# Copying a head's stacked operands chunk by chunk, in 30 DMAs instead of 12, in an eight-core causal attention kernel

## The chip, the cores and the metric

The kernel runs on the 8 cores of one Trainium2 chip, each doing its own share of the work, without any exchange between them. The metric is the device time of the slowest core in microseconds (us). Lower is better.

## The reference, cut to what matters

An input `x` of 2048 places with 128 features goes through one causal attention layer of 16 heads with 64 features each, and then through 6 windowed attention and feed-forward layers. The change touches only the first part:

```
h = layernorm(x) * (1 + ca) + sa
q, k = rope(h @ Wq), rope(h @ Wk)        # 16 heads of 64, rotary position
sim = q @ k.T * 64**-0.5                 # per head, causal mask
out = softmax(sim) @ v                   # then @ Wo, gated, added to x
```

Each core needs its own 256 places of the final output. With the halo that the 6 windowed layers need, that makes 460 query columns against all 2048 keys, in every one of the 16 heads.

## The kernel before, in words

The 16 heads are worked in 4 groups of 4 (`GROUP`). The keys come in 4 chunks of 512 places (`NCH`, `CH`). For each group, q and k are projected chunk by chunk: 4 key chunks, numbered 0 to 3, and one chunk of queries, numbered 4 (`NCH`). A chunk goes through TensorE (L497), VectorE and GpSimd (rotary position, L642, L649, L334, L335), ScalarE (L411, `round_high`) and VectorE again (L656, `split`). The last two cut it into a rounded high part and the low rest. The semaphore `high_ready` counts the first and `low_ready` the second, one per chunk. The high parts of the keys are kept in `shared_a`, the low parts in `shared_b`, and both parts of the queries in `shared_c`. In them a group's four heads lie at rows 32*j to 32*j+31, once for each half `f` of the 64 features.

TensorE wants one head's operands stacked over 128 rows: `kx` holds high keys over low keys, `qx` high queries twice, `km` high keys and `qm` low queries. There are three sets of them (`BUFFERS`), so head n uses set n % 3. SyncE (SP) fills a set by DMAs inside the on-chip memory: 12 for each head, 6 of 256 KB (`kx`, `kx`, `km`, for two halves) and 6 of 64 KB (`qx`, `qx`, `qm`). It starts them when all 5 chunks of the group are there, and, from head 3 on, when head n-3 has made its last scores. SP works through its DMAs strictly in the order of the code.

For each head TensorE first makes maxima over the keys (`maxima`, L521: eight steps, of which VectorE reduces each, L661), then 16 scores blocks (L546, L547), each followed by an exponential on ScalarE (L423), sums over the keys on VectorE (L686) and GpSimd (L349), and the product with the values (`weigh`, L565). The sum of a head is closed on VectorE (L694) and spread by TensorE (L571). Every maxima step of a head and its first scores wait for all of the head's DMAs (`wait_stacked`).

The order on every engine is one list, `STEPS1`. Group 0 is projected ahead of all heads, in the order of `ORDER1`: queries, then key chunks 3, 0, 1, 2. The heads follow. The next group is projected in the middle of the current one, during its second and third head (`PROJECT_AT`), keys first, queries last. The maxima of head n+1 stand among the steps of head n (`MAX_AT`). When head n is the last of its group, the first of them stands behind its sixth scores block and the step `den` (L571) of the head before. So head 4's first maxima step stands early in head 3, a few steps after group 1's queries were split.

Of the kernel before, what the change touches and what calls it, by code (L numbers as in the profile page):

```python
# [10 lines left out]
F32 = mybir.dt.float32  # L11
# [11 lines left out]
DH = 64  # L23
INNER = HEADS * DH
CH = 512
NCH = N // CH
# [18 lines left out]
GROUP = 4  # L45
GROUPS = HEADS // GROUP
HALF = DH // 2
BUFFERS = 3
FIRST_DMAS = 4
STACK_DMAS = 8  # L50
AHEAD = 2
PT_BUFFERS = 6
MAXW = 2 * CH
# [10 lines left out]
ORDER1 = [NCH] + XN_ORDER  # L64
# [71 lines left out]
CHUNKS = NCH + 1  # L136
# [22 lines left out]
def load_first(sp, io, keep):  # L159
    sp.dma_start(keep["edge"][:], io["edge"]).then_inc(keep["tables_in"], 16)  # L160
    sp.dma_start(keep["pairones"][:], io["pairones"]).then_inc(keep["tables_in"], 16)
    for k in range(4):
        sp.dma_start(keep["shared_c"][:, k, :], io["rope2"][k]).then_inc(keep["tables_in"], 16)
    load_qk(sp, io, keep, 0)


def causal_attention(nc, io, keep):

    with ExitStack() as ctx:
        def sb(name, shape, dt=F32):  # L170
            return ctx.enter_context(nc.sbuf_tensor(name, shape, dt))

        def sem(name):
            return ctx.enter_context(nc.semaphore(name))
# [17 lines left out]
        kx = [sb(f"kx{b}", [P, N], F32R) for b in range(BUFFERS)]  # L192
        km = [sb(f"km{b}", [DH + 2, N], F32R) for b in range(BUFFERS)]
        qx = [sb(f"qx{b}", [P, CH], F32R) for b in range(BUFFERS)]
        qm = [sb(f"qm{b}", [DH + 2, CH], F32R) for b in range(BUFFERS)]

        khigh, klow = (keep[k][:].rearrange("p (f n) -> p f n", f=2).bitcast(F32R) for k in ("shared_a", "shared_b"))
        qhigh, qlow = (keep["shared_c"][:, 2 * i:2 * i + 2, :].bitcast(F32R) for i in range(2))
# [34 lines left out]

        emptied = {k: sem(f"emptied_{k}") for k in SLOT_KINDS}
        roped_ready, half_ready, high_ready, low_ready = sem("roped_ready"), sem("half_ready"), sem("high_ready"), sem("low_ready")
        heads_in, stack_in = ([sem(f"{n}{b}") for b in range(BUFFERS)] for n in ("heads_in", "stack_in"))
        scores_full, pt_ready, pt_used = sem("scores_full"), sem("pt_ready"), sem("pt_used")
        summed = {True: sem("summed_v"), False: sem("summed_g")}
        totals, rden_ready, ots_ready, max_ready, logs_ready = (
# [10 lines left out]
                kind = SLOT_STEPS[n - 2][0]  # L250
                engine.wait_ge(emptied[kind], count_through(kind, n - 2))

        def wait_heads(engine, n):
            engine.wait_ge(heads_in[n % BUFFERS], 16 * FIRST_DMAS * (n // BUFFERS + 1))

        def wait_stacked(engine, n):
            wait_heads(engine, n)
            engine.wait_ge(stack_in[n % BUFFERS], 16 * STACK_DMAS * (n // BUFFERS + 1))

        def centre_bank(e):  # L260
            return ps[:, (6, 7, 4, 3)[e % 4], :]
# [4 lines left out]
        def chunk(c):  # L266

            return slice((NCH - 1) * CH, N) if c == NCH else slice(c * CH, (c + 1) * CH)

        def turn_of(g, c):  # L270

            return CHUNKS * g + (ORDER1.index(c) if g == 0 else c)
# [4 lines left out]
        @block.sync  # L277
        def _(sp):
            sp.dma_start(ident[:], io["ident"]).then_inc(ident_in, 16)
            sp.dma_start(ccol[:, 0:1], io["c"].rearrange("a p -> p a")).then_inc(small_in, 16)  # L280
            first, *rest = [c for ln, c in ENTRY1 if not ln]
            sp.dma_start(xraw[first], io["xT"][:, chunk(first)]).then_inc(x_in[first], 16)
            sp.dma_start(wmod, io["wmod"]).then_inc(small_in, 16)
            for c in rest:
                sp.dma_start(xraw[c], io["xT"][:, chunk(c)]).then_inc(x_in[c], 16)
            sp.dma_start(cols[:, 0:1], io["gamma"].rearrange("(p a) -> p a", a=1)).then_inc(small_in, 16)
            sp.dma_start(cols[:, 1:2], io["beta"].rearrange("(p a) -> p a", a=1)).then_inc(small_in, 16)
            sp.dma_start(wqk[:, 0], io["wqk"][:, 0]).then_inc(weights_in[0], 16)
            for c in XN_ORDER:
                sp.dma_start(cosT[:, c * CH:(c + 1) * CH], io["rope1"][0][:, c * CH:(c + 1) * CH]).then_inc(rope_in[c], 16)  # L290
                sp.dma_start(sinT[:, c * CH:(c + 1) * CH], io["rope1"][1][:, c * CH:(c + 1) * CH]).then_inc(rope_in[c], 16)
                if c == first:
                    sp.dma_start(wv[:], io["wv"]).then_inc(wv_in, 16)
                    sp.dma_start(padrows, io["pads"]).then_inc(pads_in, 16)
            sp.dma_start(masks[:], io["masks"].rearrange("a p k -> p a k")).then_inc(const_in, 16)
            sp.dma_start(wqk[:, 1], io["wqk"][:, 1]).then_inc(weights_in[1], 16)
            sp.dma_start(wo[:], io["wo"]).then_inc(wo_in, 16)
            for n in range(HEADS):
                g, j = divmod(n, GROUP)
                b, rows = n % BUFFERS, slice(HALF * j, HALF * j + HALF)  # L300

                sp.wait_ge(high_ready, CHUNKS * (g + 1))
                if n >= BUFFERS:
                    sp.wait_ge(scores_full, KB * (n - BUFFERS + 1))
                for f in range(2):

                    for dst, src in ((kx, khigh), (qx, qhigh)):
                        sp.dma_start(dst[b][HALF * f:HALF * f + HALF, :].bitcast(F32), src[rows, f, :].bitcast(F32))\
                            .then_inc(heads_in[b], 16)

                sp.wait_ge(low_ready, CHUNKS * (g + 1))
                for f in range(2):
                    for dst, r0, src in ((kx, DH, klow), (km, 0, khigh), (qx, DH, qhigh), (qm, 0, qlow)):
                        sp.dma_start(dst[b][r0 + HALF * f:r0 + HALF * f + HALF, :].bitcast(F32), src[rows, f, :].bitcast(F32))\
                            .then_inc(stack_in[b], 16)
                if j == 0 and g + 2 < GROUPS:

                    sp.dma_start(wqk[:, g % 2], io["wqk"][:, g + 2]).then_inc(weights_in[g + 2], 16)


            for n in range(HEADS - BUFFERS, HEADS):
                wait_stacked(sp, n)
            load_first(sp, io, keep)
# [41 lines left out]
        def _(act):  # L365
# [37 lines left out]
            def round_high(g, c):  # L403
                high, _, at = split_tiles(c)
                act.wait_ge(roped_ready, turn_of(g, c) + 1)
                if g == 0:
                    act.wait_ge(half_ready, turn_of(g, c) + 1)
                if g and c == 0:
                    for n in range(GROUP * g - BUFFERS, GROUP * g):
                        wait_stacked(act, n)  # L410
                nc.scalar.activation(high[:, :, at], roped[:, turn_of(g, c) % 2], ACT.Copy).then_inc(high_ready, 1)  # L411
# [1064 lines left out]
def program(nc, io):  # L1476
    with ExitStack() as ctx:
        keep = {
            "ident": ctx.enter_context(nc.sbuf_tensor("ident", [P, P], F32)),
            "gates": ctx.enter_context(nc.sbuf_tensor("gates", [P, 4], F32)),  # L1480
            "x1T": ctx.enter_context(nc.sbuf_tensor("x1T", [P, CH], F32)),
            "shared_a": ctx.enter_context(nc.sbuf_tensor("shared_a", [P, 2 * N], F32)),
            "shared_b": ctx.enter_context(nc.sbuf_tensor("shared_b", [P, 2 * N], F32)),
            "shared_c": ctx.enter_context(nc.sbuf_tensor("shared_c", [P, 4, CH], F32)),
            "qkcols": ctx.enter_context(nc.sbuf_tensor("qkcols", [P, 2, 4], F32)),
            "pairones": ctx.enter_context(nc.sbuf_tensor("pairones", [P, P], F32)),
            "edge": ctx.enter_context(nc.sbuf_tensor("edge", [P, 1], F32)),
            "ps": ctx.enter_context(nc.psum_tensor("ps", [P, 8, CH], F32)),
            "qk_in": [ctx.enter_context(nc.semaphore(f"qk_in{u}")) for u in range(2)],
            "tables_in": ctx.enter_context(nc.semaphore("tables_in")),  # L1490
        }
        causal_attention(nc, io, keep)
        windowed_layers(nc, io, keep)
        write_out(nc, io, keep)
# [107 lines left out]
```

## Time and profile before

| what | value |
|---|---|
| median of 3 runs | 1235.03 us (1234.34 to 1237.63) |
| the profiled execution's own time | 1234.67 us |
| its span, slowest core (core 1) | 1232.9 us |
| the other cores' spans | 1227.4 to 1232.7 us |
| busy shares of the span: PE, DVE, ACT, POOL | 81%, 66%, 48%, 37% |
| share of the DMA queue q1 in the time of 16 DMA engines | 21.2% |

PE is TensorE, DVE is VectorE, ACT is ScalarE, POOL is GpSimd, SPq is SyncE's queue of DMA issues. The profile lists each engine's instructions with start and duration; in brackets stands how long the engine had been idle before one, and what the profile believes released it. "issue" there means that it found no releaser. PE's ends are modelled, since matmuls overlap. The attention takes about the first 560 us of the span, the windowed layers the rest.

### The profile page before, as it was taken

To read this page: it belongs to the slowest core of one execution; us is meant where nothing else is said; L and a number is where in the kernel's file an instruction comes from. 1 tells how busy PE (TensorE), PEld (TensorE's weight loads), DVE (VectorE), ACT (ScalarE), POOL (GpSimd) and SP (SyncE) were. 2 spreads that over 40 slices of the span, in tenths; PEclk is the share of its full clock that TensorE was granted. 3 is DMA by queue.
4 is the path that set the end of the run, shared out by engine and by line. 5 is a ranking of instruction groups with operands and counts; after the bars stand their busy time and mean duration, and the time that the engine had idled before them with its cause. 6 is when DMAs were issued, how large, how long until landed. Compare 5 with 4: busy or idle time off the path is not lost. (4 is left out here: it accounts for less than half of the span.)

```text
span 1232.9 us, 17702 instructions; the slowest of 8 cores (1227.4 to 1232.9 us)
## 1 busy us (share of the span) xinstructions
PE 995.0 (81%) x5604; PEld 666.7 (54%) x5604; DVE 814.0 (66%) x1418; ACT 595.7 (48%) x1256; POOL 461.1 (37%) x466
## 2 busy tenths in 40 slices
PE   6649868988798878996788889788888888887875
PEld 2325435544354445543465767566666666675753
DVE  2846764577457844653686888888877867864572
ACT  3414323333233333443565677576666576664552
POOL 1205662547336543553333234233332332321230
PEclk9959888989899979997999999999999899977895
DMA  7084035301532063604200004004003002200000
GB/s 190 1 176 89 1 65 123 66 12 26 111 66 55 1 129 64 169 1 118 62 1 1 1 1 121 1 2 120 2 1 94 28 1 57 65 1 1 1 1 5
DMA packets 28122, 62.52 MB, mean 51 GB/s; under 512 B 6432, under 2 KB 15870, under 8 KB 23294
## 3 DMA queue, kind: packets, MB, share of 16 engines
q1 hardware_dynamic: 28032, 61.40, 21.2%
q8 instruction: 47, 0.77, 0.3%
q14 instruction: 43, 0.35, 0.1%
HBM read 29.79 MB, written 0.13 MB: 24 GB/s over the span
## 5 line engine op out<-in xcount | busy, mean ns | idle before, releaser
L423 ACT ACTIVATE pt<-ps 128x460 f32<-128x460 f32 (+3 forms) x256 | 129.1, 521 | 294.8 <-PE ps L547 249.1
L349 POOL TENSOR_TENSOR keysum<-pt,keysum 128x460 f32<-128x460 f32 (+3 forms) x160 | 182.1, 1138 | 131.0 <-ACT pt L423 118.1
L661 DVE TENSOR_REDUCE mpart<-ps 128x1 f32<-128x1024 f32 (+3 forms) x128 | 140.8, 1118 | 131.2 <-PE ps L521 105.0
L1092 POOL TENSOR_TENSOR rot<-parts 128x192 f32<-128x192 f32 (+6 forms) x192 | 113.4, 594 | 248.7 <-DVE qk L1358 124.2
L1349 DVE SCALAR_TENSOR_TENSOR parts<-ps,qkcols,shared_c 128x224 f32<-128x224 f32 (+12 forms) x384 | 140.4, 411 | 93.0 <-ACT square L1116 79.3
L1100 POOL TENSOR_TENSOR probs<-probs,rden_l 96x1024 f32<-96x1024 f32 (+4 forms) x50 | 86.7, 1735 | 179.1 <-DVE rden_l L1380 179.1
L546 PE MATMUL ps<-qx,kx 128*128 128x460 f32 (+3 forms) x256 | 118.5, 463 | 31.5 <-DVE qm L672 30.1
L1201 PE MATMUL ps<-xa,shared_b 128*128 128x224 f32 (+12 forms) x384 | 109.3, 369 | 37.9 <-DVE parts L1349 18.7
L565 PE MATMUL ps<-pt,vv 128*64 128x460 f32 (+3 forms) x512 | 117.4, 569 | 0.0
L521 PE MATMUL ps<-kx,qx 128*128 128x512 f32 (+3 forms) x256 | 85.5, 420 | 38.4 <-issue 14.0
L1208 PE MATMUL ps<-square,pairones 128*128 128x224 f32 (+12 forms) x384 | 103.3, 354 | 2.6 <-DVEq L1392 1.3
L546 PEld LDWEIGHTS ps<-qx,kx 128*128 128x128 f32 x256 | 53.1, 207 | 91.7 <-issue 76.4
L1201 PE MATMUL ps<-xa,shared_a 128*128 128x224 f32 (+12 forms) x384 | 102.3, 351 | 0.0
L1201 PEld LDWEIGHTS ps<-xa,shared_b 128*128 128x128 f32 x384 | 69.5, 207 | 56.3 <-DVE parts L1349 30.8
L547 PE MATMUL ps<-qm,km 66*128 66x460 f32 (+3 forms) x256 | 97.8, 382 | 0.0
L1129 ACT ACTIVATE rnorm<-logs,lncols 128x192 f32<-128x192 f32 (+6 forms) x192 | 87.2, 454 | 9.0 <-DVE qk L1358 2.9
L1358 DVE SCALAR_TENSOR_TENSOR qk<-rnorm,rot 128x192 f32<-128x192 f32 (+6 forms) x192 | 82.4, 450 | 4.5 <-ACT rnorm L1129 3.0
L1116 ACT ACTIVATE square<-ps 128x192 f32<-128x192 f32 (+6 forms) x192 | 61.3, 319 | 49.3 <-PE ps L1201 47.6
L1124 ACT ACTIVATE logs<-ps,lncols 128x192 f32<-128x192 f32 (+6 forms) x192 | 80.0, 417 | 6.8 <-PE ps L1208 3.9
L1208 PEld LDWEIGHTS ps<-square,pairones 128*128 128x128 f32 x384 | 69.6, 203 | 21.1 <-issue 12.8
L521 PEld LDWEIGHTS ps<-kx,qx 128*128 128x128 f32 x256 | 48.3, 204 | 56.0 <-issue 52.5
L1201 PEld LDWEIGHTS ps<-xa,shared_a 128*128 128x128 f32 x384 | 74.5, 209 | 1.5
(148 smaller groups left out, 1760.8 us busy)
## 6 DMA issues: line engine op xcount, KB each, us to landing
kx<-shared_a SPq DMA_DIRECT2D x32, 256.0 KB, 3.4
kx<-shared_b SPq DMA_DIRECT2D x32, 256.0 KB, 3.6
km<-shared_a SPq DMA_DIRECT2D x32, 256.0 KB, 3.9
shared_b<-in_Wqkv SPq DMA_DIRECT2D x6, 1024.0 KB, 6.7
shared_a<-in_turned SPq DMA_DIRECT2D x6, 1024.0 KB, 10.2
qx<-shared_c SPq DMA_DIRECT2D x64, 64.0 KB, 3.4
wv_l<-in_Wqkv SPq DMA_DIRECT2D x6, 512.0 KB, 10.9
wo_l<-in_Wo SPq DMA_DIRECT2D x6, 512.0 KB, 13.7
```

What stands on the lines that cost most here:

```text
L349: nc.gpsimd.tensor_tensor(out, new, old, ALU.mult if first else ALU.add).then_inc(summed[False], 1)
L423: nc.scalar.activation(pt[:, (KB * n + kb) % PT_BUFFERS, q], score_bank(x)[:, q], ACT.Exp, scale=DH ** -0.5).then_inc(pt_ready, 1)
L521: mm = nc.tensor.matmul(slot(n)[:, c0 - k0:c1 - k0], qx[u][:, i * P:(i + 1) * P], kx[u][:, c0:c1], start=True, stop=c1 < keys)
L546: nc.tensor.matmul(bank[:, q0:CH], kx[u][:, keys], qx[u][:, q0:CH], start=True, stop=False)
L547: mm = nc.tensor.matmul(bank[:, q0:CH], km[u][:, keys], qm[u][:, q0:CH], start=False, stop=not own)
L565: nc.tensor.matmul(out_bank(h)[DH * half:DH * half + DH, q], vv[:, b, h % GROUP, :], pt[:, (KB * h + b) % PT_BUFFERS, q], start=b < 2, sto ...
L661: nc.vector.tensor_reduce(mpart[:, h % 2, i, k:k + 1], slot(n)[:, 0:k1 - k0], AX.X, ALU.max)\
L1092: nc.gpsimd.tensor_tensor(rot[:, tile_no(p, i) % TILE_BUFFERS, 0:cols], parts[:, t % TILE_BUFFERS, 0, 0:cols], parts[:, t % TILE_BUFFERS, ...
L1129: nc.scalar.activation(rnorm[:, tile_no(p, i) % TILE_BUFFERS, 0:cols], logs[:, 0:cols], ACT.Exp, scale=-0.5, bias=lncols[:, 2:3])\
L1201: mm = nc.tensor.matmul(out(use), w[:, l % 2, f:f + P], xa[l % 2][:, c0:c0 + cols], start=True, stop=True)
L1208: nc.tensor.matmul(side(n["side"])[:, 0:cols], pairones[:], square[:, tile_no(p, i) % TILE_BUFFERS, 0:cols], start=True, stop=True).then_i ...
L1349: ins = nc.vector.scalar_tensor_tensor(out=parts[:, t % TILE_BUFFERS, r, 0:cols], in0=src(use), scalar=qkcols[:, l % 2, k:k + 1], in1=tabl ...
```

## The change

For the first head of each group (heads 0, 4, 8, 12) the stack is no longer copied at once. SP goes through the group's chunks in the order in which they are split and copies each one's share as soon as `low_ready` counts it: 6 DMAs of 64 KB for each of the 5 chunks, 30 in all. The other three heads of a group keep 12 DMAs, now without waits on `high_ready` and `low_ready`. The semaphores `heads_in` and `stack_in` become one. The bytes copied are the same.

```diff
-STACK_DMAS = 8
+STACK_DMAS = 12
+PIECE_DMAS = 6 * NCH + 6
...
         def wait_stacked(engine, n):
-            wait_heads(engine, n)
-            engine.wait_ge(stack_in[n % BUFFERS], 16 * STACK_DMAS * (n // BUFFERS + 1))
+            engine.wait_ge(stack_in[n % BUFFERS], 16 * sum(PIECE_DMAS if m % GROUP == 0 else STACK_DMAS for m in range(n % BUFFERS, n + 1, BUFFERS)))
...
-                sp.wait_ge(high_ready, CHUNKS * (g + 1))
                 if n >= BUFFERS:
                     sp.wait_ge(scores_full, KB * (n - BUFFERS + 1))
...
+                if j == 0:
+                    for c in ORDER1 if g == 0 else [*range(NCH), NCH]:
+                        at = slice(0, CH) if c == NCH else chunk(c)
+                        sp.wait_ge(low_ready, turn_of(g, c) + 1)
+                        for f in range(2):
+                            for dst, r0, src in ((qx, 0, qhigh), (qx, DH, qhigh), (qm, 0, qlow)) if c == NCH \
+                                    else ((kx, 0, khigh), (kx, DH, klow), (km, 0, khigh)):
+                                sp.dma_start(dst[b][r0 + HALF * f:r0 + HALF * f + HALF, at].bitcast(F32), src[rows, f, at].bitcast(F32))\
+                                    .then_inc(stack_in[b], 16)
+                else:
```

On SP, head 4 (first head of group 1) before. Its DMAs follow those of head 3, and the load of the next weights (`wqk`) stands behind them:

```order
L308 DMA kx<-shared_a 32x2048 [waits scores_full,high_ready]
L308 DMA qx<-shared_c 32x512
L308 DMA kx<-shared_a 32x2048
L308 DMA qx<-shared_c 32x512
L314 DMA kx<-shared_b 32x2048 [waits low_ready]
L314 DMA km<-shared_a 32x2048
L314 DMA qx<-shared_c 32x512
L314 DMA qm<-shared_c 32x512
```

The other half (four more of L314) follows. The same place after the change: the end of key chunk 3 and all of the query chunk:

```order
L307 DMA kx<-shared_a 32x512 [waits low_ready]
L307 DMA kx<-shared_b 32x512
L307 DMA km<-shared_a 32x512
L307 DMA kx<-shared_a 32x512
L307 DMA kx<-shared_b 32x512
L307 DMA km<-shared_a 32x512
L307 DMA qx<-shared_c 32x512 [waits low_ready]
L307 DMA qx<-shared_c 32x512
L307 DMA qm<-shared_c 32x512
L307 DMA qx<-shared_c 32x512 x2
L307 DMA qm<-shared_c 32x512
L316 DMA wqk<-in_wqk 128x512
```

Six DMAs now stand behind the wait for the last chunk, where twelve stood. For head 0 the chunk that comes last is a key chunk. The order of work on the other four engines is unchanged; only the waits on the stack are one instead of two. On PE this is head 4's first maxima step, behind the closing of head 2's sum, before:

```order
L547 MATMUL ps<-qm,km 128x460
L571 MATMUL ps<-keysum,ones 128x460 [waits emptied_project,totals]
L521 MATMUL ps<-kx,qx 128x512 [waits consts_ready,emptied_row,stack_in1,heads_in1]
L521 MATMUL ps<-kx,qx 128x512
L565 MATMUL ps<-pt,vv 64x460 [waits pt_ready,ots_ready,emptied_values]
```

and after, where all lines below the edit are two lines higher:

```order
L545 MATMUL ps<-qm,km 128x460
L569 MATMUL ps<-keysum,ones 128x460 [waits emptied_project,totals]
L519 MATMUL ps<-kx,qx 128x512 [waits emptied_row,consts_ready,stack_in1]
L519 MATMUL ps<-kx,qx 128x512
L563 MATMUL ps<-pt,vv 64x460 [waits pt_ready,ots_ready,emptied_values]
```

Nothing moved here; one name left the list of waits.

## Rows read from the trace of the kernel before

**Rows 1.** PE's waits: who released it, total us, times, longest us.

```profile
PE ps L521 <- issue: 14.0, 3, 4.7
PE ps L521 <- DMA qm<-shared_c: 12.6, 1, 12.6
```

**Rows 2.** Timeline at the entry: start us, us, instruction, count, [idle before].

```profile
50.15 2.29 DVE L656 TENSOR_TENSOR shared_b<-roped,shared_a 128x1024 fp32r<-128x1024 f32 x1
...
56.08 2.29 DVE L656 TENSOR_TENSOR shared_b<-roped,shared_a 128x1024 fp32r<-128x1024 f32 x1
...
61.40 3.56 DVE L656 TENSOR_TENSOR shared_b<-roped,shared_a 128x1024 fp32r<-128x1024 f32 x2
...
63.73 0.60 SPq L308 DMA_DIRECT2D kx<-shared_a  x1
...
72.53 1.26 SPq L314 DMA_DIRECT2D qm<-shared_c  x1
...
74.44 0.51 SPq L308 DMA_DIRECT2D kx<-shared_a  x1
...
75.48 1.72 PE L521 MATMUL ps<-kx,qx 128*128 128x512 f32 x4 [12.61 <-DMA qm<-shared_c]
```

**Rows 3.** Timeline around head 4's first maxima step, all engines.

```profile
165.28 2.19 DVE L656 TENSOR_TENSOR shared_b<-roped,shared_a 128x1024 fp32r<-128x1024 f32 x1
...
173.89 0.51 SPq L308 DMA_DIRECT2D kx<-shared_a  x1
173.89 1.23 DVE L656 TENSOR_TENSOR shared_c<-roped,shared_c 128x1024 fp32r<-128x1024 f32 x1 [2.76 <-ACT shared_c L411]
...
178.50 3.95 POOL L349 TENSOR_TENSOR keysum<-pt,keysum 128x460 f32<-128x460 f32 x3
178.91 1.90 PE L571 MATMUL ps<-keysum,ones 128*128 128x460 f32 x2 [0.86 <-DVE keysum L694]
...
182.45 1.25 SPq L314 DMA_DIRECT2D qm<-shared_c  x1
...
184.41 0.51 SPq L308 DMA_DIRECT2D kx<-shared_a  x1
...
185.47 1.19 PE L521 MATMUL ps<-kx,qx 128*128 128x512 f32 x2 [4.66 <-issue]
...
186.60 3.34 PE L565 MATMUL ps<-pt,vv 128*64 128x460 f32 x8
186.70 1.23 DVE L661 TENSOR_REDUCE mpart<-ps 128x1 f32<-128x1024 f32 x1 [7.84 <-PE ps L521]
```

**Rows 4.** Timelines at the first maxima step of heads 8 and 12.

```profile
312.08 1.26 SPq L314 DMA_DIRECT2D qm<-shared_c  x1
...
315.06 1.19 PE L521 MATMUL ps<-kx,qx 128*128 128x512 f32 x2 [4.65 <-issue]
...
441.71 1.26 SPq L314 DMA_DIRECT2D qm<-shared_c  x1
...
444.74 1.19 PE L521 MATMUL ps<-kx,qx 128*128 128x512 f32 x2 [4.66 <-issue]
```

**Rows 5.** SP's issues of lines L308 and L314: duration ns min/median/max; landing us.

```profile
L308 SPq DMA_DIRECT2D qx<-shared_c x32: 567/577/582, 64.4 to 498.8; - x32
...
L314 SPq DMA_DIRECT2D qm<-shared_c x32: 783/1260/1393, 69.1 to 505.3; - x32
...
DMA to landing us min/median/max: 2.4/3.7/5.5
```

**Rows 6.** Stretches, core 1: length, PE busy (count), granted clock, DMA share, GB/s.

```profile
173.00:176.40 3.40, 3.40 (x11) 0.50 0.41 82
...
179.80:183.20 3.40, 1.01 (x2) 0.50 0.95 195
...
186.60:190.00 3.40, 3.40 (x10) 0.50 1.02 205
190.00:193.40 3.40, 2.22 (x11) 0.99 0.99 218
...
210.60:214.00 3.40, 3.40 (x9) 0.50 1.03 212
```

More of the change, by code:

```diff
@@ L48 @@
 BUFFERS = 3
-FIRST_DMAS = 4
-STACK_DMAS = 8
+STACK_DMAS = 12
+PIECE_DMAS = 6 * NCH + 6
 AHEAD = 2
@@ L235, in causal_attention @@
         roped_ready, half_ready, high_ready, low_ready = sem("roped_ready"), sem("half_ready"), sem("high_ready"), sem("low_ready")
-        heads_in, stack_in = ([sem(f"{n}{b}") for b in range(BUFFERS)] for n in ("heads_in", "stack_in"))
+        stack_in = [sem(f"stack_in{b}") for b in range(BUFFERS)]
         scores_full, pt_ready, pt_used = sem("scores_full"), sem("pt_ready"), sem("pt_used")
@@ L251, in wait_slot_free @@
                 engine.wait_ge(emptied[kind], count_through(kind, n - 2))
-        def wait_heads(engine, n):
-            engine.wait_ge(heads_in[n % BUFFERS], 16 * FIRST_DMAS * (n // BUFFERS + 1))
         def wait_stacked(engine, n):
-            wait_heads(engine, n)
-            engine.wait_ge(stack_in[n % BUFFERS], 16 * STACK_DMAS * (n // BUFFERS + 1))
+            engine.wait_ge(stack_in[n % BUFFERS], 16 * sum(PIECE_DMAS if m % GROUP == 0 else STACK_DMAS for m in range(n % BUFFERS, n + 1, BUFFERS)))
         def centre_bank(e):
@@ L300, in _ @@
                 b, rows = n % BUFFERS, slice(HALF * j, HALF * j + HALF)
-                sp.wait_ge(high_ready, CHUNKS * (g + 1))
                 if n >= BUFFERS:
                     sp.wait_ge(scores_full, KB * (n - BUFFERS + 1))
[L305 to L315, printed above, removed]
+                if j == 0:
[8 more added lines that the diff above has]
+                else:
+                    for f in range(2):
+                        for dst, r0, src in ((kx, 0, khigh), (qx, 0, qhigh), (kx, DH, klow), (km, 0, khigh), (qx, DH, qhigh), (qm, 0, qlow)):
+                            sp.dma_start(dst[b][r0 + HALF * f:r0 + HALF * f + HALF, :].bitcast(F32), src[rows, f, :].bitcast(F32))\
+                                .then_inc(stack_in[b], 16)
                 if j == 0 and g + 2 < GROUPS:
```

## The prediction

> **What bounds the kernel now.** I read the page first. TensorE (PE) is busy 81% of the span and no other engine over 66%, so the question is where PE stands idle for the thing that the change touches. PE's waits by releaser answer that. Two entries belong to L521, the maxima step, and are large: 12.6 us once, for the last DMA of a stack, and 14.0 us in three waits of 4.7 us at most, with no releaser named ("issue") [rows 1]. No other wait of PE is put down to a stack DMA.
>
> The timeline shows what each is. At the entry, SP starts head 0's twelve DMAs at 63.73, the twelfth is issued at 72.53, and PE begins head 0's maxima at 75.48, 2.95 us later, having been idle for 12.61 us [rows 2]. At head 4 the twelve start at 173.89, the twelfth is issued at 182.45, and PE's L521 starts at 185.47, 3.02 us later, after 4.66 us of idleness [rows 3]. At heads 8 and 12 the distances from the last issue to L521 are 2.98 and 3.03 us, the idle times 4.65 and 4.66 us [rows 4]. That the same 3.0 us stands between the last issue and PE's start four times is my evidence that the nameless waits are waits for the stack, since the profile does not say so. The L521 in question also waits for the place in PSUM that the last `row` step frees, and that one is older than 178.50, when all engines had gone on. Of the remaining stacks (heads 1 to 3, 5 to 7 and so on) none is waited for.
>
> So four places count, and PE is what ends each: everything behind L521 in PE's order (the eight products L565, then scores, and through these ScalarE) starts later by the whole stall. VectorE (DVE) is idle for 7.84 us before its next instruction there, and GpSimd has finished its sums at 182.45 (178.50 + 3.95) [rows 3]. Neither would take PE's place as the bound if PE came 4.7 us earlier.
>
> **The change, part by part.** *What a small DMA costs to issue.* After the change all 30 are 64 KB with 2 KB rows, as those of `qx` are now. An issue of `qx` at L308 takes 0.577 us (at most 0.582), and with the gap to the next one I take 0.62. The twelve of head 0 took 72.53 + 1.26 - 63.73 = 10.06 us, 0.84 each [rows 2], since some last longer: that of `qm` at L314, also of 64 KB, has a median of 1.26 [rows 5]. In each half it comes behind 256 KB copies, and the DMA engines are busy 0.95 of the time meanwhile [rows 6]. I read these longer ones as SP held back by queued bytes. The pieces behind the last chunks carry a quarter or less of the bytes, so I expect 0.62, keep 0.84 as one bound, and 1.26 for a rival. From the issue to the landing I take the 2.98 us of the four stalls; the fastest landing is 2.4 us [rows 5].
>
> *The entry.* The splits of the last two chunks are the pair that starts at 61.40 and ends at 64.96. A split beside GpSimd's work takes 2.29 us, so the first of them ends at 63.69 [rows 2]. The pieces of the earlier three chunks (splits ending at 52.44 and 58.37, and one before them) need 6 x 0.62 = 3.7 us each, fit between the splits, and cost nothing. Without that cover they would queue in front of the last twelve. For the last two chunks twelve DMAs remain, from 63.7 on, as before. The last is issued at 63.7 + 11 x 0.62 = 70.5 and has landed at 73.5, in place of 75.48: 2.0 us gained. With 0.84 for each it lands at 75.9, a loss of 0.4; with 0.62 and 2.4 us to land, a gain of 2.6.
>
> *Heads 4, 8 and 12.* The wait for the last chunk now goes by `low_ready` rather than `high_ready`: the query split ends at 173.89 + 1.23 = 175.12, 1.23 us later than SP started before [rows 3]. Then six DMAs follow in place of twelve. The last key chunk was split at 165.28 + 2.19 = 167.47, so its six pieces are issued by 171.2, well before, and hide behind PE's work. The last of the six is issued at 175.14 + 5 x 0.62 = 178.24 and has landed at 181.2. PE's previous work, L571, ends at 178.91 + 1.90 = 180.81. What stays of the stall is 0.4 us, so 4.66 - 0.4 = 4.3 us are gained each time. Bounds: nothing stays (4.66), or, with 0.84 for each, landing at 182.3 and 3.2 us gained. What is late next is PE itself.
>
> *The clock.* PE runs at half clock (1.2 GHz) from 173.0 to 190.0, and at full clock (2.4 GHz) after; the low stretch contains the stall (PE busy 1.01 of 3.40 us in 179.8 to 183.2), and the clock rises after a stretch in which PE was busy throughout [rows 6]. Elsewhere a low stretch of 3.4 us is followed by full clock after one such busy stretch [rows 6]. Without the stall PE is busy from 180.8 on, and I expect the clock back at about 183.2 instead of 190.0. Before, the work behind the stall spent 190.0 - 185.47 = 4.5 us at half clock; then it would spend 183.2 - 180.8 = 2.4 us. The 2.1 us that run at full clock instead take half as long, so 1.1 us are saved; nearly all of them are L565's eight products, PE's own work (3.34 us at half clock [rows 3]). Bounds: 2.3 us if all 4.5 run at full clock, and a loss of 2.3 us if the stretch kept its end at 190.0, since 9.2 us of work would then run at half clock instead of 4.5.
>
> *Waits, SP and the DMA engines.* One wait fewer before each L521 costs or gives nothing while another wait of the same instruction comes last. SP gives 18 x 0.62 = 11 us more to each group; it lies in the gaps between splits, where SP otherwise waits. Behind the pieces on SP stand the next weights and the next head's stack. They start when the first stack is done, so earlier than now (184.41 for head 5 [rows 3]), and nobody waits for them today. Bytes are unchanged.
>
> The Trainium skill speaks against such a change: "DMA: Bandwidth & Descriptors", section "Rules for kernel authors", says to coalesce many small transfers into a large one, as one pays mostly overhead under 64 KB. The pieces are exactly at that size. By the rows the overhead of an issue is 0.58 us whatever the size, and it is paid while nobody waits; by the rule, read as a price per DMA that doesn't fall with its size, the result is the rival of half the gain, below.
>
> *Sum.* 2.0 + 3 x (4.3 + 1.1) = 18.2 us. The profiled execution took 1234.67 us (span 1232.9), 0.4 less than the median of 1235.03, which gives 1216.5 against its own time and **1216.8 us** against the median.
>
> **The rivals.**
>
> *Half the gain: small DMAs take as long to issue as the mixed ones, 0.84 us.* For it speaks that the shortest issue, 0.51, is that of a 256 KB copy [rows 2]: size is not all. Then the entry gives -0.4, the three places 3.2 each, without help from the clock: 9.2 us, 1226. The same figure, within 2 us, comes out if the stalls go but the low clock stretch keeps its end: 2.0 + 3 x (4.3 - 2.3) = 8, 1227.
>
> *No change to speak of: the three nameless waits are not for the stack.* Then only the entry gains, 2 us: 1233. Against it stand the four equal distances of 3.0 us.
>
> *Slower: SP becomes the bound through the number of DMAs.* The 1.26 us of `qm`, a 64 KB copy in the fourth place of each run of L314, could be the true price once several DMAs are under way, whatever their bytes. With d per issue the entry costs 12 d - 10.1, and each of the three places gives (185.47 - 2.98) - 175.14 - 5 d = 7.35 - 5 d. Both together are zero at 22.05 + 10.1 = 27 d, d = 1.19 us. At 1.26 the kernel loses 5.0 at the entry and gains 1.05 three times: 1237; at 1.4 it is 1241. Against it: the `qx` copies, of the same shape, take 0.567 to 0.582 us at L308 in all 32 cases [rows 5], though each but the first pair stands behind other copies under way.
>
> **How the numbers follow.** The forecast gets 0.70, half the gain with the clock's variant 0.20, no change 0.06, slower 0.04. The forecast's own range goes from 1235.0 - 2.6 - 3 x (4.66 + 2.3) = 1211.5 to 1221. Low clock stretches elsewhere (such as that of 3.4 us at 210.6 [rows 6], which costs at most 1.7 us) can come or go when the program's times shift; one or two of them lower the bound to 1209. Upwards the range reaches into the second case, to 1225. A measurement of this kernel can tell about 0.3%, 3.7 us, from no change. Faster by more than that: the first two cases, 0.90; within it 0.06; slower 0.04.
>
> **What the changed profile would show.** Right: of L521's waits (L519 then) the nameless ones are gone or under 1 us each; the wait at the entry has shrunk by some 2 us; SP's small issues take about 0.58 us; the last piece for head 4 is issued some 3 us after the end of the query split; ScalarE's gap there is shorter by the stall; the low clock stretch around it is shorter than 17 us. Wrong: PE still stands before that maxima step (pieces slow to issue or to land: half the gain), small issues of 1.2 us (slower), the same idle time with the stack long landed (no change), or a gap of like size that opens a little later, at a wait for VectorE or GpSimd.

## The result and the profile after

The changed kernel took 1219.57 us in the median of 4 runs, against 1235.07 before. The ratio is 0.9856 (95% interval 0.9822 to 0.9891), which is 17.8 us less. In one of the four runs some cores ran at a lower clock than the others (1250 us), and such runs enter no ratio and no mean over runs below. The profiled execution has a span of 1217.0 us on its slowest core, now core 6, and of 1208.6 to 1214.7 on the others.

The page's first lines, and PE's idle time ahead of the maxima step, now L519, by what ended it (total us, times). They answer to [rows 1]:

```profile
span 1217.0 us, 17630 instructions; the slowest of 8 cores (1208.6 to 1217.0 us)
## 1 busy us (share of the span) xinstructions
PE 994.6 (82%) x5604; PEld 669.1 (55%) x5604; DVE 814.4 (67%) x1418; ACT 595.1 (49%) x1256; POOL 460.6 (38%) x466
```

```profile
  DMA km<-shared_a: 9.8, 1
...
  DMA qm<-shared_c: 1.5, 1
```

PE does the same work (994.6 us busy, 995.0 before). The three nameless waits of 4.7 us are gone; on this core one of 1.5 us is left, and it now has a name, the stack's last DMA. The wait at the entry is 9.8 us, where it was 12.6.

Timeline at the entry of core 6, SP and PE; it answers to [rows 2]:

```profile
62.94 0.51 SPq L307 DMA_DIRECT2D kx<-shared_a  x1
...
69.82 0.59 SPq L307 DMA_DIRECT2D km<-shared_a  x1
...
71.88 1.76 PE L519 MATMUL ps<-kx,qx 128*128 128x512 f32 x4 [9.79 <-DMA km<-shared_a]
```

Twelve small DMAs run from 62.94 to 70.41, 0.62 us each in the mean (70.41 is the end of the last, 69.82 + 0.59), and PE starts 2.06 us after the last issue, not 2.95. The 3.60 us between this start and that of before (75.48) are not all the change's: 0.8 of them is that the work ahead of the wait ended earlier on this core (71.88 - 9.79 = 62.09, before 75.48 - 12.61 = 62.87).

The same core at head 4, all engines, which answers to [rows 3]:

```profile
171.52 2.01 DVE L654 TENSOR_TENSOR shared_c<-roped,shared_c 128x1024 fp32r<-128x1024 f32 x1 [2.96 <-ACT shared_c L409]
...
173.56 1.14 SPq L307 DMA_DIRECT2D qx<-shared_c  x2
...
176.18 1.04 PE L569 MATMUL ps<-keysum,ones 128*128 128x460 f32 x2
176.64 0.59 SPq L307 DMA_DIRECT2D qm<-shared_c  x1
...
178.69 0.73 PE L519 MATMUL ps<-kx,qx 128*128 128x512 f32 x2 [1.47 <-DMA qm<-shared_c]
...
179.35 1.76 PE L563 MATMUL ps<-pt,vv 128*64 128x460 f32 x8
```

Six DMAs follow the query split, and L519 starts 5.1 us after the split's end at 173.53, where it was 10.4 us (185.47 - 175.12). At heads 8 and 12 of the same core nothing is left of the wait: L519 follows L569 at once.

```profile
299.62 1.90 PE L569 MATMUL ps<-keysum,ones 128*128 128x460 f32 x2 [0.90 <-DVE keysum L692]
300.97 1.40 PE L519 MATMUL ps<-kx,qx 128*128 128x512 f32 x2
```

SP's issues of the 30 pieces (ns, min/median/max) and their landing, which answer to [rows 5]:

```profile
L307 SPq DMA_DIRECT2D kx<-shared_b x32: 590/592/1279, 52.8 to 414.1; - x32
L307 SPq DMA_DIRECT2D km<-shared_a x32: 590/591/599, 53.5 to 414.7; - x32
...
DMA to landing us min/median/max: 1.9/2.0/2.8
```

And the clock around head 4 on core 6 (stretch, its length, PE busy, granted clock, DMA share, GB/s), which answers to [rows 6]:

```profile
167.50:174.20 6.70, 5.35 (x15) 0.50 0.15 34
174.30:177.60 3.30, 2.73 (x9) 0.99 0.42 99
177.70:181.00 3.30, 2.31 (x10) 1.00 0.83 230
```

On this core the low stretch ends at 174.2, ahead of the maxima step and not 4.5 us behind it. So L563's eight products take 1.76 us and not 3.34. This is one of two pictures. Cores 0, 5 and 6 show it. On the other five the clock is low again for 3.4 us just over head 4's maxima step, PE reaches that step about 0.4 us later in the stretch, and it waits for the stack 0.1 us at most. Core 3:

```profile
175.45 1.34 PE L569 MATMUL ps<-keysum,ones 128*128 128x460 f32 x2 [1.11 <-DVE keysum L692]
176.79 1.22 PE L519 MATMUL ps<-kx,qx 128*128 128x512 f32 x2
177.95 2.50 PE L563 MATMUL ps<-pt,vv 128*64 128x460 f32 x8
```

Both pictures end alike, with boundary stretches (defined next) of 34.3 to 34.6 us at head 4.

For the whole I cut the execution into stretches by the starts of PE instructions: the first maxima step; the first `row` step (L532 before) of heads 3 and 4, 7 and 8, 11 and 12, between which the three waits lie; and PE's first instruction of the windowed layers. Means over the 8 cores of each profiled execution, us:

| kernel | start of head 0's maxima | the three boundary stretches | attention until | windowed layers | mean span | slowest |
|---|---|---|---|---|---|---|
| before | 75.5 | 40.7, 40.7, 40.7 | 569.3 | 661.8 | 1231.1 | 1232.9 |
| the change | 71.7 | 34.4, 34.6, 34.5 | 548.4 | 663.8 | 1212.3 | 1217.0 |

The attention is 20.9 us shorter and the layers, which the change does not touch, are 2.0 us longer. The slowest core gains less than the mean (15.9 and 18.8 us). Its layers are 2.0 us longer too (665.7 against 663.7), so the difference lies in the attention: on core 6 it lasts until 551.4, 3.0 us longer than in the mean, and on before's slowest core until 569.2.

How much of a boundary stretch was waiting? At heads 4, 8 and 12 PE waited 5.3, 5.0 and 4.7 us before (means over the cores, 4.6 to 5.9 on single ones), and 0.6, 0.0 and 0.2 us after. So of the 18.6 us that the three stretches lost, 14.2 were waiting, 4.7 each. The other 4.4 us, 1.5 each, lie in what PE does around the wait, where L563 takes 1.76 or 2.50 us in place of 3.34.

### The profile page after: what moved, and what is told of

Its sections match the earlier page's. It is cut to its first block and busy times, and to the rows that moved or that the text cites. A ratio compares the mean times of both kernels' runs of the same rounds, so it can differ in the third digit from the quotient of the medians.

```text
span 1217.0 us, 17630 instructions; the slowest of 8 cores (1208.6 to 1217.0 us)
## 1 busy us (share of the span) xinstructions
PE 994.6 (82%) x5604; PEld 669.1 (55%) x5604; DVE 814.4 (67%) x1418; ACT 595.1 (49%) x1256; POOL 460.6 (38%) x466
## 5 line engine op out<-in xcount | busy, mean ns | idle before, releaser
L1199 PE MATMUL ps<-xa,shared_b 128*128 128x224 f32 (+12 forms) x384 | 109.8, 371 | 37.9 <-DVE parts L1347 18.8
L563 PE MATMUL ps<-pt,vv 128*64 128x460 f32 (+3 forms) x512 | 117.4, 570 | 0.0
L519 PE MATMUL ps<-kx,qx 128*128 128x512 f32 (+3 forms) x256 | 85.4, 420 | 23.1 <-DMA km<-shared_a 9.8
L544 PEld LDWEIGHTS ps<-qx,kx 128*128 128x128 f32 x256 | 53.1, 208 | 90.3 <-issue 74.5
L1140 ACT ACTIVATE vb<-ps 128x512 f32<-128x512 f32 (+4 forms) x50 | 29.8, 597 | 83.4 <-PE ps L1214 83.3
```

Source lines behind the costliest of these rows:

```text
L544: nc.tensor.matmul(bank[:, q0:CH], kx[u][:, keys], qx[u][:, q0:CH], start=True, stop=False)
L563: nc.tensor.matmul(out_bank(h)[DH * half:DH * half + DH, q], vv[:, b, h % GROUP, :], pt[:, (KB * h + b) % PT_BUFFERS, q], start=b < 2, sto ...
L1199: mm = nc.tensor.matmul(out(use), w[:, l % 2, f:f + P], xa[l % 2][:, c0:c0 + cols], start=True, stop=True)
```

## The experiments

Each ratio is to the kernel before in runs beside it, with its 95% interval. The columns from the start of the maxima to the layers are those of the table above and come from one profiled execution each. The last column is steadier: the mean span of the 8 cores over all runs, and the same of the kernel before beside it. For all kernels that follow:

| kernel | ratio | start of maxima | boundary stretches | attention until | layers | mean span, all runs |
|---|---|---|---|---|---|---|
| entry alone, late start elsewhere | 1.0039 (1.0015 to 1.0064) | 71.5 | 45.6, 41.9, 44.3 | 572.3 | 662.4 | 1235.3, before 1230.6 |
| heads 4, 8, 12 alone, late start at the entry | 0.9899 (0.9859 to 0.9939) | 75.8 | 34.5, 34.3, 34.4 | 553.1 | 663.1 | 1216.2, before 1230.6 |
| 12 DMAs in two parts | 0.9848 (0.9814 to 0.9882) | 72.1 | 34.5, 34.5, 34.6 | 547.6 | 663.8 | 1211.3, before 1230.6 |
| all heads in 30 | 0.9897 (0.9856 to 0.9938) | 71.5 | 34.2, 34.0, 34.4 | 552.9 | 664.0 | 1217.4, before 1230.6 |
| entry alone, clean | 1.0011 (0.9987 to 1.0035) | 71.3 | 40.9, 40.8, 40.7 | 567.4 | 665.3 | 1229.8, before 1230.9 |
| heads 4, 8, 12 alone, clean | 0.9872 (0.9832 to 0.9912) | 74.2 | 34.5, 34.5, 34.5 | 549.3 | 665.0 | 1214.8, before 1230.9 |
| kx and qx first | 0.9792 (0.9750 to 0.9833) | 68.5 | 34.1, 34.2, 34.3 | 542.5 | 665.2 | 1207.0, before 1230.9 |
| the change again | 0.9844 (0.9786 to 0.9902) | 71.7 | 34.3, 34.3, 34.4 | 548.2 | 663.3 | 1211.8, before 1230.9 |
| before, 1.8 us between the parts | 1.0065 (1.0044 to 1.0085) | 74.5 | 40.8, 40.8, 40.7 | 570.8 | 671.7 | 1241.7, before 1231.4 |
| entry alone, the same | 1.0031 (1.0008 to 1.0053) | 71.8 | 40.8, 40.7, 40.7 | 568.1 | 670.3 | 1237.3, before 1231.4 |
| the change, the same | 0.9882 (0.9853 to 0.9911) | 71.7 | 34.4, 34.1, 34.4 | 549.3 | 664.2 | 1214.0, before 1231.4 |

**The change's halves, first try.** Pieces for head 0 alone, then for heads 4, 8 and 12 alone (cut to the lines that matter):

```diff
-                if j == 0:
+                if n == 0:            # the other kernel: if j == 0 and g:
...
                 else:
+                    sp.wait_ge(low_ready, CHUNKS * (g + 1))
```

> Chunk-wise copy for head 0 alone; heads 4, 8, 12 copied at once as before. Theory (each stall on the stack is worth its own length, plus the clock around it): PE's wait for head 0's stack falls from 12.6 to 9.8 us, the three waits of 4.7 us stay, the time falls by about 3.4 us to 1231.7. Rival (what is gained at the entry is given back by low clock stretches that move): 1234 to 1236. If the three nameless waits were not for the stack they would stay here too, so this run does not tell that.

> Chunk-wise copy for heads 4, 8 and 12 alone; head 0 copied at once as before. Theory: the wait at the entry stays 12.6 us, the three others fall to 1.5 us or less, and the boundary stretches of the attention get 6 us shorter each, 18 us in all, of which the rest of the program may lose up to 3: 1216.5 to 1220. Rival (the waits are not for these stacks): they stay, 1235. Rival (the clock's share comes only together with the earlier entry): 3 x 3.2, 1225.

Both were unclean, and the first usefully so. The added wait starts the 12 DMAs at `low_ready`, while before the first four of them went out at `high_ready`. With pieces at the entry alone the kernel became slower. At head 4 of its slowest core the twelve start at 174.15, PE was done with its earlier work at 177.77, and it stood for 7.88 us:

```profile
176.73 1.04 PE L570 MATMUL ps<-keysum,ones 128*128 128x460 f32 x2
185.65 1.22 PE L520 MATMUL ps<-kx,qx 128*128 128x512 f32 x2 [7.88 <-DMA qm<-shared_c]
```

The waits at heads 4, 8 and 12 grew from 5.3, 5.0 and 4.7 us to 7.6, 6.2 and 6.4 in the mean of the cores. That the nameless waits are for the stack is hereby shown from the other side: a later stack makes them longer, and now they carry its name. The boundary stretches grew to 45.6, 41.9 and 44.3 us, by more than the waits. At heads 4 and 12 much of the rest lies behind the maxima step, at a lower clock. This is core 1 from head 4's maxima step to its `row` step, before and in this run (stretch, its length, PE busy, granted clock, DMA share, GB/s):

```profile
185.40:208.50 23.10, 20.21 (x85) 0.90 0.45 98
```

```profile
185.60:212.00 26.40, 23.53 (x85) 0.75 0.39 86
```

In the other half-kernel the late start hit the entry, where PE waited 13.8 us and not the 12.6 that I expected. Its waits at heads 4, 8 and 12 fell to 1.5 us or less.

**The halves, clean.** The `else` branch is that of before, for the heads not in pieces:

```diff
                 else:
+                    for ready, stacked in ((high_ready, ((kx, 0, khigh), (qx, 0, qhigh))),
+                                           (low_ready, ((kx, DH, klow), (km, 0, khigh), (qx, DH, qhigh), (qm, 0, qlow)))):
+                        sp.wait_ge(ready, CHUNKS * (g + 1))
```

> As the run on the entry alone, but heads 4, 8, 12 copied exactly as in the kernel before (first four DMAs already at high_ready, then eight). Theory: the three waits are back at 4.7 us, the wait at the entry is 9.8, the time falls by 3.4 us, to 1231.7. Rival (an earlier start moves the work against the low clock stretches so that the later waits grow and the gain is lost): 1234 to 1238, with longer stretches around heads 4, 8, 12 than the 40.7 us of before.

> As the run on heads 4, 8, 12 alone, but head 0 copied exactly as in the kernel before (start at high_ready). Theory: entry wait 12.6 us, the three others 1.5 or less, the stretches around them 34.4 in place of 40.7 us; the gain of the whole change less that of the entry, 1219 to 1222. Rival (the two parts need one another): over 1225.

The waits on the slowest cores are near what I expected: at the entry 9.8 and 12.6 us, and at heads 4, 8 and 12 together 15.4 in the first (6.0 at head 4, where I expected 4.7) and 1.5 (14.1 less the 12.6) in the second. But the entry alone brings no gain that can be told from nothing, where 3.4 us were expected. In its profiled execution the maxima start 4.2 us earlier (2.9 by the shorter wait, 1.3 because the work ahead of it ended earlier), the attention ends 1.9 us earlier, and the layers are 3.5 us longer. The boundary stretches, which the rival suspected, grew by 0.3 us in all. The 3.5 us say less than they seem to: this execution has the longest mean span of eleven (1232.7 us, their mean is 1229.8). Over all of them the mean span is 1.1 us below that of before, with single executions of 1226.4 to 1232.7 against 1229.0 to 1235.7. So alone the entry shows less than the 2.9 us of its wait, and how much of the rest goes in the layers is not shown. This kernel also has the one semaphore in place of two, so merging them is not what makes the change faster.

Heads 4, 8 and 12 alone give 15.8 us (1.28%). Their three stretches are 6.2 us shorter each. Beside this half the entry does count. The whole change has mean spans of 1211.5 to 1212.5 us in five runs, this kernel 1214.2 to 1215.5 in four: 2.7 us lie between the means, close to the 2.8 us by which the entry's wait shrank.

**Thirty DMAs or twelve.** Heads 4, 8 and 12 keep 12 DMAs, with the keys' six sent at the last key chunk and the queries' six behind the query split:

```diff
+                elif j == 0:
+                    for last, stacked in ((NCH - 1, ((kx, 0, khigh), (kx, DH, klow), (km, 0, khigh))), (NCH, ((qx, 0, qhigh), (qx, DH, qhigh), (qm, 0, qlow)))):
+                        sp.wait_ge(low_ready, turn_of(g, last) + 1)
```

> Head 0 in chunk-wise pieces; heads 4, 8, 12 with the old 12 DMAs, but in two parts: the six of 256 KB after the last key chunk's split, the six of 64 KB after the query split. Theory (only what stands behind the last split counts): the same six small DMAs follow the query split, so within 1.5 us of the changed kernel at each of the three places, 1219 to 1224, the upper end if the big copies, started some 6 us earlier, still hold SP and the DMA engines back. Rival (all key chunks have to go out early for the gain): 3 us and more lost at each place, 1229.

The same as the change (0.9848 and 0.9844 to 0.9856). SP's queue on its slowest core shows also what bytes do to an issue:

```profile
164.10 0.51 SPq L314 DMA_DIRECT2D kx<-shared_a  x1
164.65 0.58 SPq L314 DMA_DIRECT2D kx<-shared_b  x1
165.27 0.75 SPq L314 DMA_DIRECT2D km<-shared_a  x1
166.06 1.32 SPq L314 DMA_DIRECT2D kx<-shared_a  x1
167.43 1.26 SPq L314 DMA_DIRECT2D kx<-shared_b  x1
168.73 1.34 SPq L314 DMA_DIRECT2D km<-shared_a  x1
172.67 1.13 SPq L314 DMA_DIRECT2D qx<-shared_c  x2
173.84 0.58 SPq L314 DMA_DIRECT2D qm<-shared_c  x1
```

From the fourth of 256 KB on, one takes 1.3 us to issue. The small ones behind a pause take 0.6 each (1.13 for two `qx`, 0.58 for `qm`). So `qm`'s 1.26 us of before belonged to the copies ahead of it. What counts at heads 4, 8 and 12 is what stands behind the last split. The early key chunks in pieces are not needed there.

**All heads in pieces.**

```diff
-                if j == 0:
+                if True:
```

> All 16 heads in 30 DMAs. Theory (a small DMA costs 0.63 us of SP and nothing else): head 1's pieces run from 71 to 90 and land at 92, where PE wants them at about 88.5, so 3 to 4 us are lost there, little elsewhere: 1222 to 1225. Rival (many small DMAs burden the memory or the queues, so that compute slows or landings take longer): over 1230.

As the theory had it: PE waits 3.86 us for head 1's stack on the slowest core, at 92.24 (3.5 in the mean of the cores), and the attention ends 4.5 us later than in the change (1223.7 us in all). 216 more DMAs than in the change cost what their queue keeps waiting.

**What the maxima don't need, last.** `km` and `qm` are copied behind `kx` and `qx` and counted by a semaphore of their own (SP's part is cut here):

```diff
+        def wait_for_maxima(engine, n):
+            wait_count(engine, stack_in, n, STACK_DMAS * 2 // 3, PIECE_DMAS * 2 // 3)
...
-                wait_stacked(pe, h)
+                wait_for_maxima(pe, h)
```

> The changed kernel with km and qm, which the maxima don't read, copied behind kx and qx and counted by a semaphore of their own, so that maxima wait for kx and qx alone. In front of PE's first maxima step 8 DMAs in place of 12 follow the last but one split at the entry, and 4 in place of 6 follow the query split at heads 4, 8, 12. Theory (issue time of 0.63 us each on SP is what PE waits for): the entry wait falls by 2.5 us, the others by 1.3: 6 us in all below the changed kernel, 1213. Rival (the gain is lost to the clock or to the next wait): 1217 to 1220.

PE's row at the entry:

```profile
68.91 1.75 PE L532 MATMUL ps<-kx,qx 128*128 128x512 f32 x4 [7.25 <-DMA kx<-shared_b]
```

The wait fell by 2.5 us, as 4 x 0.63 says, and the waits at heads 4, 8 and 12 are under 0.2 us on every core. The ratio is 0.9792. The intervals of this ratio and of the change's just overlap, but the mean spans do not: 1206.3 to 1207.7 us in five runs, 1211.5 to 1212.5 in five of the change. The boundary stretches gained only 0.3 us more each, not 1.3, since in the change a wait of 0.3 us was left there in the mean. Of the 5.9 us by which the attention ends earlier, about 1.8 lie in places that I did not look at.

**The change again.**

> The changed kernel itself, once more, beside the others on one chip: 1218 to 1220 by all theories.

The ratio is 0.9844, so the first result repeats.

**A delay between the two parts.** On VectorE, at the attention's end, in three kernels:

```diff
             v.wait_ge(emptied["out"], HEADS // 2)
+            nc.vector.memset(parts[:], 0.0)
```

> The kernel before with one memset of 128x2048 numbers on VectorE (about 2 us) between the attention and the windowed layers, which begin after it. Theory (the layers' length depends on how their work falls against TensorE's low clock stretches): the layers, 661.8 us in the mean of the cores before, change by 1 us or more although their work is the same, and the total does not move by just 2.0. Rival: layers unchanged within 0.5 us, 1237.

> The kernel with head 0 alone in pieces (heads 4, 8, 12 exactly as before), with the same memset of 2 us. Theory: if its layers are long (665.3 us in the mean) only for where they begin, a later beginning brings them back towards 662 and the total does not rise by 2, perhaps falls: 1235 to 1239. Rival (the layers are longer for another reason): 665 us again, 1241.

> The changed kernel with the same memset. Theory: layers' length moves from 663.8 us by 1 us or more in either direction, the total by something other than 2. Rival: 1221.5.

The memset took 1.76 us. It made the kernel before 0.65% slower, 8.0 us; its layers took 671.7 us in place of 661.8, with the same instructions. With the entry alone in pieces the layers went from 665.3 to 670.3, so the later start did not bring them back, against my guess. In the changed kernel their mean stayed (663.8 and 664.2), but the single cores did not: they lay between 662.0 and 665.7 us and now lie between 659.8 and 671.8. Over all runs, the delay lengthened the mean span by 10.3, 7.5 and 1.9 us in the three kernels (the last two against other runs of the same kernel without it, so to about 1 us). The layers of core 0 in the kernel before and with the delay (length, PE busy, granted clock, DMA share, GB/s):

```profile
569.00:1232.60 663.60, 539.85 (x3814) 0.91 0.12 32
```

```profile
573.30:1244.90 671.60, 548.58 (x3814) 0.89 0.10 31
```

The same 3814 matmuls are 8.7 us longer in PE's busy time at a mean clock of 0.89 in place of 0.91. The entry alone, clean, shows 544.26 us and 0.90 on its slowest core, whose layers took 668.1. Two cores of the changed kernel with the delay, in one and the same execution, show that the time at which the layers begin does not settle it:

```profile
547.90:1219.50 671.60, 548.53 (x3814) 0.89 0.10 31
```

```profile
547.70:1207.50 659.80, 535.89 (x3814) 0.92 0.10 32
```

These are cores 0 and 1. So the layers' length goes with the clock that PE is granted in them, and 1.8 us of delay is enough to shift it. What sets the clock in them is not shown.

## Why the prediction came out, step by step

The forecast was 1216.8 us in a range of 1209 to 1225; 1219.6 was measured. The mechanism at the waits was right. Several of its terms had the wrong size, and one silent assumption did not hold.

*The nameless waits are for the stack*: right, shown by their disappearance in the change and their growth to 7.9 us with a later stack.

*An issue of 64 KB costs 0.62 us*: 0.63 (0.59 and the gap; one of the 120 pieces took 1.28). That rules out the rivals at 0.84 and 1.26 us per piece. The early pieces hide between the splits, as said: SP is idle from 50.7 to 52.3 and so on.

*2.98 us from issue to landing*: too long, measured 2.0. I took a figure of DMAs queued behind 256 KB copies for DMAs with nothing queued ahead. This helped the entry by 1 us: its wait shrank by 2.8 us, not 2.0. At heads 4, 8 and 12 it is one reason why less waiting is left than forecast.

*Heads 4, 8, 12: 4.3 us each for the stall and 1.1 for the clock*: the stretches are 6.2 us shorter, 18.6 in all, where 16.2 were forecast. Both terms were too small: the waits shrank by 4.7 us each in the mean of the cores, and 1.5 us each came from around them. The forecast had the clock back at about 183.2, behind the maxima step. On cores 0, 5 and 6 it comes back before that step. PE's earlier work then ends sooner (L569 takes 1.04 us, 1.90 on before's slowest core), meets the stack 1.5 us early, and what follows runs at full clock. On the other five a low stretch of 3.4 us lies over the step. The size of the clock's gain was near, its course was not.

*Nothing else moves*: this was wrong, and it is the assumption behind the sum, that what is gained at one place is gained at the end. The entry's shorter wait is worth 2.7 us in mean span beside the other half, and 1.1 us, not clear of nothing, alone. The attention gained 20.9 us, more than the 18.2 of the sum; 0.9 of them is that the work ahead of the entry's wait ended earlier, which the change does not touch. The layers gave 2.0 back. The total came out near the forecast because these two errors have opposite signs, and that is luck.

Of the Trainium skill's rule on coalescing small transfers ("DMA: Bandwidth & Descriptors", "Rules for kernel authors") which is to coalesce them into one large transfer, as one pays mostly overhead under 64 KB, the trace shows the overhead, 0.59 us per issue, but no loss by it until the queue was made long enough to delay head 1.

## What to carry to other kernels

When an engine waits for a group of copies, count what is issued behind the last thing that the copies need, times the issue time, plus one landing. Shorten that tail: send early what is ready early, and last what the first reader does not read; in these runs the total number of DMAs mattered only where their queue delayed the next group. A gain of less than about 1% in one stage of such a program has to be measured at the end, since the length of the other stages can go up and down by as much. The mean span over all cores and several runs separates kernels that the slowest core's time does not, and one profiled execution can be an untypical one.

## What the runs showed that I had not expected

Copies of 256 KB between 32 partitions and 32 partitions hold SP for 1.26 to 1.34 us each from the fourth on, where 64 KB behind a pause take 0.51 to 0.59. Landing takes 2.0 us with little queued and 3.0 behind such copies, from the last issue to PE's start.

The windowed layers, with identical instructions, took 656.8 to 671.9 us over all cores of all profiled executions. A delay of 1.76 us lengthened them by 9.9 us in the mean in one kernel and by 0.4 us in another, where single cores moved apart by up to 12 us.

What stays open is what sets the layers' clock: no run varied the delay in steps, and two cores whose layers began within 0.2 us of each other got 0.89 and 0.92. Open too is why the entry's gain shows beside the other half and hardly alone.
